# First scores among the last query projections, target rows normalised again by GpSimd, reciprocals spread by DMA, first output projection earlier

## The diff under test

In the first stage, TensorE issues the four score chunks of the first head between the projections of the last three target groups; these groups now share one pair of PSUM banks. The last source group's keys are stacked head by head with a semaphore for each (`stack_last`, `s_klast`), and the first head's queries are loaded ahead of the others. `PLACE` permutes the probability buffers. `ht_scr`, `scale` and `store_target` are gone: in the last stage raw `h_target` rows are loaded into `htin`, and `residual` on GpSimd normalises them again from kept moments. In the last stage the transposes and the spreading of reciprocals on TensorE are gone: `store_reciprocals` writes them to DRAM after each pair, `spread_reciprocals` reads them back over 32 partitions for each head, and GpSimd multiplies the context. `project_out(0)` and `project_out(1)` move up in TensorE's stream.

```diff
@@ TensorE
-            project(5, 0)
-            turn(6)
-            project(5, 1)
-            project(6, 0)
-            turn(7)
-            project(6, 1)
-            project(7, 0)
-            project(7, 1)
...
+            project(5, 0)
+            pe.wait_ge(s_tc, (LAST_SOURCE + 2) * DC)
+            pe.wait_ge(s_lo, (LAST_SOURCE + 1) * DC)
+            for g in range(NG - 1):
+                pe.wait_ge(s_kst[g], 16 * 3 * HG)
+            pe.wait_ge(s_q0, 64)
+            keys_ready(0)
+            scores(0, 0)
+            turn(6)
+            project(5, 1)
+            scores(0, 1)
+            project(6, 0)
+            scores(0, 2)
+            turn(7)
+            project(6, 1)
+            scores(0, 3)
+            project(7, 0)
+            project(7, 1)
+            turn_probs(0, 0, 0)
...
-            pe.wait_ge(s_mx, NPAIR * PCH)
-            pe.wait_ge(s_hsel, 1)
-            pe.wait_ge(s_den, 2 * GB // 2)
-            turn_rden(0)
-            turn_rden(1)
             turn_probs(TRIPS, -1, 3)
+            project_out(0)
             context(TRIPS, -2)
-            spread(0)
...
-            project_out(0)
-            spread(1)
+            project_out(1)
             context(TRIPS, -1)
             sum_parts(TRIPS, -1)
             drained()
-            pe.wait_ge(s_den, NPAIR)
-            turn_rden(2)
-            turn_rden(3)
-            project_out(1)
             turn3(0)
             pe.wait_ge(s_sumc, NPAIR * DC)
             for g in range(NG):
                 ffn1(g)
-                if g + 2 < NG:
-                    spread(g + 2)
@@ VectorE
+            masked_min(0, 0)
+            low(5, (0,))
+            shift(6)
+            masked_min(0, 1)
+            low(5, (1,))
+            masked_min(0, 2)
+            low(6, (0,))
+            shift(7)
+            masked_min(0, 3)
+            low(6, (1,))
+            low(7)
+            copy_full(0, 0, 0)
...
-                    dve.wait_ge(s_hts, 16 * NG)
                     dve.wait_ge(s_tp, DC * len(STEPS))
...
-                    dve.wait_ge(s_htin, 16 * (g + 1))
+                    dve.wait_ge(s_res, tb + 1)
                     dve.scalar_tensor_tensor(hid[:, j, :], hid[:, j, :], nmaskf[:, tb:tb + 1], htin[:, j, :],
                                              ALU.mult, ALU.add).then_inc(s_h2, 1)
+                if g == 0:
+                    copy_full(TRIPS, -1, 4)
+                    denominators(TRIPS, -1)
@@ GpSimd
+            def residual(g, js=range(GB)):
+                k = TARGETS[g]
+                pool.wait_ge(s_w1, 16)
+                pool.wait_ge(s_htin, 16 * (g + 1))
+                for j in js:
+                    pool.tensor_scalar(htin[:, j, :], htin[:, j, :], mv_h[:, k, j, 0:1], rstd_h[:, k, j:j + 1],
+                                       ALU.subtract, ALU.mult).then_inc(s_cen, 1)
+                for j in js:
+                    pool.wait_ge(s_cen, GB * g + j + 1)
+                    pool.tensor_tensor(htin[:, j, :], htin[:, j, :], s1_row[:], ALU.mult).then_inc(s_res, 1)
...
+            def normalise(g):
+                w = DC * GT // NORM_PIECES
+                pool.wait_ge(s_cin[g], 16)
+                pool.wait_ge(s_rsp[g], 16 * H)
+                for k in range(NORM_PIECES):
+                    c, at = k * w // GT, slice(k * w % GT, k * w % GT + w)
+                    pool.tensor_tensor(cins[g][:, c, at], cins[g][:, c, at], rsps[g][:, c, at],
+                                       ALU.mult).then_inc(s_cn, 1)
...
             body(TRIPS - 1, True)
+            normalise(NG - 2)
...
             norm3(0)
+            residual(1)
             for g in range(NG):
                 gelu_low(g)
                 if g + 1 < NG:
                     norm3(g + 1)
                 add_x(g)
+                if g == 0:
+                    normalise(NG - 1)
+                if g + 2 < NG:
+                    residual(g + 2)
@@ DMA queue
-                    sp.dma_start(htin[:], rows(ht_scr, g + 1)).then_inc(s_htin, 16)
+                    sp.dma_start(htin[:], rows(h_target, g + 1)).then_inc(s_htin, 16)
+                if g == 0:
+                    sp.wait_ge(s_dst, 16 * NPAIR)
+                    spread_reciprocals(NG - 1)
```

More of the change, by code:

```diff
@@ L60 @@
 PR = 4
+PLACE = (0, 1, 3, 2)
 MR = 16
@@ L97, in program @@
         htin = sb("htin", [P, GB, D])
+        s1_row = sb("s1_row", [P, D])
+        mv_t = sb("mv_t", [P, 2 * NG, GB, 2])
+        rstd_t = sb("rstd_t", [P, 2 * NG, GB])
+        wo = sb("wo", [P, DC, D])
+        rows2 = sb("rows2", [P, 3, D])
         ident = sb("ident", [P, P])
         part_sel = sb("part_sel", [P, HD])
-        head_sel_r = sb("head_sel_r", [H, D], F32R)
         minhalf = sb("minhalf", [P, MR])
@@ L105, in program @@
         half_neg = sb("half_neg", [P, GB])
-        nmask_i = sb("nmask_i", [NB, P], I32)
-        nmask_r = sb("nmask_r", [NB, P])
-        bias_r = sb("bias_r", [5 * DC, P])
+        nmask_i = wo[0:NB, 0, 0:P].bitcast(I32)
+        nmask_r = wo[0:NB, 0, P:2 * P]
+        bias_r = wo[0:5 * DC, 1, 0:P]
         bias_c = sb("bias_c", [P, 3 * DC])
@@ L123, in program @@
         spare = probT[:, 1, :, :].rearrange("p b t -> p (b t)")
-        s1_bc = spare[:, 0:D]
-        wqkv = spare[:, D:D + 3 * DC * D].rearrange("p (w c n) -> p w c n", w=3, c=DC)
-        ofs = D + 3 * DC * D
+        wqkv = spare[:, 0:3 * DC * D].rearrange("p (w c n) -> p w c n", w=3, c=DC)
+        ofs = 3 * DC * D
         wo_early = spare[:, ofs:ofs + DC * D].rearrange("p (c n) -> p c n", c=DC)
@@ L145, in program @@
         ofs = 12 * GB
[L146 to L149, removed]
+        mv_x = small_f[:, ofs:ofs + NS * GB * 2].rearrange("p (k b s) -> p k b s", k=NS, s=2)
+        ofs += 2 * NS * GB
+        eps_x, var_h, root_h, mean_r, nbias_h, nmean_x = (
             small_f[:, ofs + a * NS * GB:ofs + (a + 1) * NS * GB].rearrange("p (k b) -> p k b", k=NS)
-            for a in range(7))
+            for a in range(6))
+        mv_h, rstd_h = mv_t[:, :, :, :], rstd_t[:, :, :]
         w12 = mask[:, 0, :, :]
@@ L161, in program @@
         w1l, w2h, w2l = (kst[:, h, :] for h in range(3))
-        W1L_HEAD, W2H_HEAD, W2L_HEAD = range(3)
+        W1L_HEAD, W2H_HEAD, W2L_HEAD, HID_HEAD = range(4)
+        NORM_PIECES = 2 * DC
         hidTh, hidTl = (k1[:, 3 * N + s * DC * GT:3 * N + (s + 1) * DC * GT].rearrange("p (c n) -> p c n", c=DC)
@@ L166, in program @@
                       for s in range(2))
-        rdT = q1[0:H, 1, :].rearrange("p (g s n) -> p g s n", g=2, s=2)
+        rsps = [hid_place.bitcast(F32) for hid_place in (hidTh, hidTl, hidTh)]
         w1h_c, w1l_c = (w.rearrange("p (c f) -> p c f", c=DC) for w in (w1h, w1l))
@@ L174, in program @@
         cins = [cin0[:], cin1[:], cin2[:], cin_rest]
+        rsps.append(probT[:, :, :, :].rearrange("p b s t -> p (b s t)")[:, DC * GT:2 * DC * GT].rearrange(
+            "p (c n) -> p c n", c=DC))
         m1 = mask[:, 1, :, :].rearrange("p a n -> p (a n)")
-        s2_bc = m1[:, 0:D]
-        b2_bc = m1[:, D:2 * D]
-        bo_bc = m1[:, 2 * D:3 * D]
+        s2_bc, b2_bc, bo_bc = (rows2[:, k, :] for k in range(3))
         hid = m1[:, 1024:2048].rearrange("p (b d) -> p b d", d=D)
@@ L198, in program @@
         s_rows = sem("mask_and_biases_loaded")
-        s_w1 = sem("ln1_loaded")
+        s_w1 = sem("ln1_scale_loaded")
         s_wq = sem("query_weights_loaded")
@@ L226, in program @@
         s_xn = sem("normalised")
-        s_sc = sem("scaled")
+        s_cen = sem("residual_normalised")
+        s_res = sem("residual_scaled")
         s_tp = sem("rows_transposed")
@@ L235, in program @@
         s_parts = [sem(f"parts_stored{r}") for r in range(FR + 2)]
-        s_kst = [sem(f"keys_stacked{g}") for g in range(NG)]
+        s_kst = [sem(f"keys_stacked{g}") for g in range(NG - 1)]
+        s_klast = [sem(f"last_keys_stacked{hh}") for hh in range(HG)]
         s_own = sem("keys_copied_in_own_quadrant")
@@ L242, in program @@
         s_qst = [sem(f"queries_stacked{b}") for b in range(2)]
-        s_hts = sem("targets_stored")
+        s_q0 = sem("first_head_queries_stacked")
         s_htin = sem("targets_loaded")
@@ L269, in program @@
         s_xr = sem("x_loaded")
[L270 to L274, removed]
         s_cn = sem("context_normalised")
+        s_dst = sem("reciprocals_stored")
+        s_rsp = [sem(f"reciprocals_spread{g}") for g in range(NG)]
         s_wo = sem("output_projected")
@@ L350, in program @@
         SOURCES = [k for k, (kind, _) in enumerate(STEPS) if kind == "s"]
+        TARGETS = [k for k, (kind, _) in enumerate(STEPS) if kind == "t"]
         LAST_SOURCE = SOURCES[-1]
@@ L389, in stored_until, with turn_bank @@
             return [len([q for q in QUERY_SLOTS[:n] if q == r]) for r in range(FR + 2)]
+        TURN_BANK = (0, 0, 0, 0, 0, 0, 4, 4)
+        PROJECTION_BANK = (2, 6, 2, 6, 2, 6, 6, 6)
         def projection(k, m):
-            return bank[(2, 6)[k % 2] + m]
```

(169 more changed lines are left out.)

57 lines of the change are left out of this document (12 added, 45 removed).

## What the kernel has to compute

```python
h  = relu(layernorm(x))
hs = ln1(h); ht = ln1(h_target)                  # rows masked by nodemask
q, k, v = ht @ Wq + bq, hs @ Wk + bk, hs @ Wv + bv
probs = softmax(where(adj != 0, q k^T / sqrt(32), -1e30))
ht = ht + mask(probs @ v @ Wo + bo)
ht = mask(ln2(ht))
out = x + ht + gelu(ht @ W1) @ W2
```

## Baseline

| | before |
|---|---|
| time, median of three runs | 690.9 us |
| time of the profiled execution | 690.33 us |
| its span | 688.6 us |
| TensorE busy | 661.1 us (96%) |
| VectorE busy | 550.2 us (80%) |
| ScalarE busy | 527.9 us (77%) |
| GpSimd busy | 253.7 us (37%) |
| mean granted TensorE clock, as a share of full speed | 0.992 |

### Profiler output for the unedited kernel

How to read it: one execution, slowest core, us unless ns; L and a number is a source line. 1 busy time by engine, 2 the same in 40 slices (tenths; PEclk the granted TensorE clock), 3 DMA queues, 4 the chain that set the end, 5 groups by cost and what they waited for, 6 DMA issues and landing times.

```text
span 688.6 us, 14888 instructions
## 1 busy us (share of the span) xinstructions
PE 661.1 (96%) x5638; PEld 505.7 (73%) x5638; DVE 550.2 (80%) x1035; ACT 527.9 (77%) x804; POOL 253.7 (37%) x390
## 2 busy tenths in 40 slices
PE   4999699999999999999999999999999998999998
PEld 2555477777777777777777777777777776888887
DVE  6976588888888888888888888888888877746632
ACT  3556489999899899989998998999899964442541
POOL 3679236205503530550263055026304321322231
PEclk9999799999999999999999999999999999999999
DMA  9969930150050005005100600510060013020210
GB/s 299 350 155 225 357 90 1 31 163 9 10 177 16 2 19 175 10 9 171 24 1 15 178 10 9 162 31 1 12 243 10 9 39 100 1 93 1 91 62 31
DMA packets 36529, 58.38 MB, mean 85 GB/s; under 512 B 2510, under 2 KB 27883, under 8 KB 34283
## 3 DMA queue, kind: packets, MB, share of 16 engines
q1 hardware_dynamic: 36458, 57.44, 27.4%
HBM read 40.65 MB, written 10.49 MB: 74 GB/s over the span
## 4 chain that ended last, share of the span: by engine, by line
PE 79%; POOL 7%; issue 5%; DVE 4%; DMA 3%; ACT 1%; SPq 1%; POOLq 0%; DVEq 0%
PE score L1340 17%; PE pv L1370 17%; PE trB L1358 12%; PE trC L1358 11%; PE trA L1358 10%; POOL kst L678 2%; PE score L1465 2%; POOL probT L638 1%; POOL probT L623 1%; DMA ht_scr<-probT 1%; PE trA L1384 1%; PE pv L1492 1%; DVE probT L933 1%; PE trA L1492 1%; DMA htin<-ht_scr 1%
## 5 line engine op out<-in xcount | busy, mean ns | idle before, releaser
L1084 DVE CUSTOM_DVE_ANT_0 prob<-score,mask 128x1024 f32<-128x1024 f32 x256 | 302.4, 1218 | 21.6 <-PE score L1340 21.6
L827 ACT ACTIVATE prob<-prob,minrow 128x2048 f32<-128x2048 f32 x128 | 256.2, 2001 | 7.6 <-POOL minrow L703 5.6
L1340 PE MATMUL score<-kst,qst 128*128 128x512 f32 x512 | 183.9, 441 | 2.2 <-DVE minhalf L1084 2.2
L703 POOL TENSOR_SCALAR minrow<-minhalf 128x1 f32<-128x1 f32 x128 | 37.2, 291 | 303.3 <-DVE minhalf L1084 261.1
L646 POOL TENSOR_SCALAR mask<-mask 128x256 f32<-128x256 int32 x112 | 120.9, 1079 | 9.0
L1370 PE MATMUL pv<-probT,vals 128*32 128x256 f32 x2048 | 123.8, 382 | 0.0
L1358 PE MATMUL trB<-ident,prob 128*128 128x128 f32 x704 | 108.7, 277 | 2.0 <-ACT prob L827 1.2
L1358 PE MATMUL trC<-ident,prob 128*128 128x128 f32 x704 | 107.8, 276 | 0.1
L1358 PEld LDWEIGHTS trB<-ident,prob 128*128 128x128 f32 x704 | 83.1, 141 | 28.5 <-issue 8.8
L1358 PE MATMUL trA<-ident,prob 128*128 128x128 f32 x640 | 97.5, 275 | 3.4 <-DVE probT L1062 1.8
L1358 PEld LDWEIGHTS trC<-ident,prob 128*128 128x128 f32 x704 | 83.8, 141 | 19.7 <-ACT prob L827 6.2
(11 more groups left out here) (162 smaller groups left out, 806.4 us busy)
## 6 DMA issues: line engine op xcount, KB each, us to landing
mask<-in_adj SPq DMA_DIRECT2D x8, 2048.0 KB, 9.8
qst<-parts_scr SPq DMA_DIRECT2D x32, 256.0 KB, 9.9
kst<-qst SPq DMA_DIRECT2D x48, 128.0 KB, 3.5
parts_scr<-mask SPq DMA_DIRECT2D x6, 512.0 KB, 6.7
ctx_scr<-csum SPq DMA_DIRECT2D x16, 128.0 KB, 2.0
mask<-in_L_gnn_W SPq DMA_DIRECT2D x2, 1024.0 KB, 6.3
htin<-ht_scr SPq DMA_DIRECT2D x4, 512.0 KB, 5.8
mask<-in_x SPq DMA_DIRECT2D x4, 512.0 KB, 3.9
```

The lines of the kernel that those rows point to most:

```text
L703: pool.tensor_scalar(minrow[:, t % (MR // 2):t % (MR // 2) + 1], minhalf[:, 2 * t % MR:2 * t % MR + 1], minhalf[:, (2 * t + 1) % MR:(2 * t ...
L827: act.activation(a, a, ACT.Exp, bias=minrow[:, t % (MR // 2):t % (MR // 2) + 1], scale=-1.0, accum_out=denrow[:, p % 2, c, h:h + 1]).then_ ...
L1084: dve.tensor_tensor_reduce(out=prob[:, (t + PR // 2) % PR, half * CH:(half + 1) * CH], in0=score[n % 2][:], in1=mask[:, p % 2, c, half * C ...
L1340: mm = pe.matmul(score[n % 2][:, k * GT:(k + 1) * GT], qst[:, p % 2, h, c * P:(c + 1) * P], kst[:, h, at:at + GT], start=True, stop=True)
```

## Timing with the edit

Slower: a run takes 3.1% more time than it did.

| | before | after |
|---|---|---|
| time, median, measured side by side | 691.39 us | 712.24 us (711.42 to 713.34) |
| time of the profiled execution | 690.33 us | 712.75 us |
| its span | 688.6 us | 710.9 us |
| TensorE busy | 661.1 us (96%) | 665.2 us (94%) |
| GpSimd busy | 253.7 us (37%) | 285.1 us (40%) |

The changed kernel is slower: the ratio is 1.0309, with a 95% interval of 1.0292 to 1.0326.

The account below looks back on a forecast made before the run. The prediction took TensorE to bound the loop and the FFN stage. From 690.9 us, 7.5 gained at the start and 4 at the tail, against 7.5 of stalls from GpSimd's work, gave about 687 us, range 682 to 693.

Parts of the forecast that it names:

- 2 to 3 us of stall in each group: Last stage, three FFN groups: TensorE stalls for low parts of the GELU queued behind GpSimd's residual work, 7.5 us in all.
- taken as 0.75 us: Last stage, GpSimd: estimated time of one scaling of floats in the residual work; the nearest, from integers, took 1.10 us.
- 3 to 5 were forecast: Last stage, each of three FFN groups: GpSimd's scalings and products delay VectorE by 3 to 5 us, its additions overlapped.
- The start: Before the loop: store wait removed, first minima moved and clock restored, together about -7.5 us.
- the store's wait: Start: the loop's first copy of probabilities no longer waits for the target rows to be stored, 5.5 us gained.
- the first minima moved between the projections: Start: the four first minima move between the last projections, about 1 us gained.
- the restored clock: Start: TensorE no longer runs at a granted clock of 0.50 and 0.82 until 90 us, another 1 us gained.
- The tail: After the loop: TensorE loses four spreads and four transposes of reciprocals, some 4 us of it on the path.
- the way to the first FFN product: Between the loop and the first FFN product: about 3 of the 4 us gained.
- Behind the first FFN product: Last stage after the first FFN product: about 1 of the 4 us gained.
- The other side: Scaling takes 1.10 us, start gains only 5.5, three stalls of about 4.5 outweigh gains: about 695 us; slower given 0.18.

## Afterwards

### Why the prediction was wrong

The changed kernel took 712.24 us against 691.39, 20.9 us more; forecast were 687, in a range of 682 to 693.

**The main cause: the residual on GpSimd, 23.6 us.** In each of three groups of the last stage GpSimd normalises the target rows again, between their landing and VectorE's addition. With this work left out, and the raw rows added, the kernel took 688.63 us: 712.24 - 688.63 = 23.6 us, or 7.9 us a group. With all of it kept, but loaded and done earlier, it took 688.93 us. So the work costs by where it stands. In the profiles, the three stretches from the start of the second FFN product to the first product of the next group took 71.8 us in the changed kernel and 45.6 us with the work left out. Of these 26.2 us, 17.9 us are idle time of TensorE; in the other 8.3 us it does the same products more slowly, which fits the low clock behind each gap (0.68 and 0.80 of full speed in the two stretches of 10 us around the first). Ahead of these three stretches the kernel without the work was 2.6 us slower in its profile, which leaves 23.6 us. No run changed the clock alone.

**The step that failed: "2 to 3 us of stall in each group".** The prediction named the mechanism: a longer way from landing to use, VectorE's low parts of the GELU queued behind it, GpSimd's too, and TensorE in need of both at once. It mis-sized the term by a factor of three, 7.9 us against 2 to 3, in four places.

- A scaling of one block of 128 rows was taken as 0.75 us although the nearest one in the profile before, from integers, took 1.10; it took 1.23. With about 0.8 for each product, the eight operations took 8.0 us.
- VectorE's additions did not overlap for nothing. Beside GpSimd one took a median of 939 ns, not the 476 before. In the first of the three groups the last addition ended 9.6 us after landing (586.96 to 596.59), where it had been 2.0 us (585.57 to 587.57): 7.6 us later, where 3 to 5 were forecast.
- Slack was assumed that was not there. With the scalings left out and only the four products kept, about 3 us of work, a group still cost 4.0 us (700.5 us in one execution, against 688.63).
- After each gap, of 4 to 6 us, TensorE came back at the low clock, and the prediction charged no clock there.

**The start: 7.5 us forecast, 2.7 gained.** The prediction counted the store's wait, the first minima moved between the projections, and the restored clock. The 5.5 us wait for the store of target rows did go, and so did the low clock behind it. But GpSimd now copies the last keys ahead of its last row statistics; ScalarE waits 3.7 us for those, and the next queries' high parts stand behind in its stream. Their low parts, the shifts and the next projection follow, TensorE idles 4.1 us, and its clock falls to 0.55 in the stretch from 64 to 70 us. With ScalarE's order alone changed, the high parts first, the kernel took 706.83 us, 5.4 us less: that and the 2.7 make 8.1 us. So the 7.5 us were there to be had; the prediction argued from VectorE's list in the new order and left out ScalarE's wait.

**The tail: 4 us forecast from transposes and spreads taken off TensorE, about nothing gained.** With the residual's work left out, the last stage took as long as before, from the start of the loop's third-last set of context products to the end 135.9 us against 136.2. Of this, the way to the first FFN product took 27.4 us instead of 28.2, a gain of about 1 us where 3 were forecast. In the changed kernel the second output projection stands ahead of the last context product; VectorE waits 3.8 us for the last sum, TensorE idles 1.57 us ahead of the transposes, where it had no gap, and its clock reads 0.83 from 570 to 580 us where it read 1.00. From the waits and the timeline of the changed kernel:

```profile
DVE csum L1154 <- PE trA L1426: 3.8, 1, 3.8
```

```profile
573.63 1.87 PE L1524 MATMUL score<-ident,vals 128*128 128x128 f32 x8 [1.57 <-ACT vals L968]
```

Behind the first FFN product, with the residual's work left out, nothing of the 1 us that was forecast shows: 108.5 us to the end against 108.0. The first FFN product of the first group took 13.6 us there, partly at the low clock, against 11.4 in the next group. This part was not isolated by a run.

**The other side.** The prediction's way to a slower kernel, 695 us, named a part of the cause, a full-price scaling, and stopped at stalls of 4.5 us a group; 7.9 were measured.

### What to carry to other kernels

Work that is moved to an idle engine was priced here by the slack between its input and its first reader, not by the engine's busy share (37% here): ask when the input lands, what stands behind the work in that engine's own stream, and what stands behind the reader's wait. When an operand has to be transformed after landing, load it one step earlier into a buffer that is already dead; here that, with the work moved forward in GpSimd's stream, turned 23.6 us into nothing measurable (688.93 us against 688.63 without the work), with all the work kept. After reordering one engine's stream, walk the others' streams for an operation that now waits at their head, as the 3.7 us on ScalarE did.

### What the runs showed of the hardware

- On GpSimd, a scaling of 128x256 floats by two per-partition columns (a subtraction and a multiplication in one instruction) took a median of 1230 ns, a product of two such tiles 744 ns: the form with one tile as input was the slower. The Trainium skill, GPSIMD Engine Reference, section 4.1 Engine selection, says that operations with one input run at about line rate there and those with two at about half of VectorE's speed. The trace does not agree in order for this two-step form, and the measurement decides.
- VectorE's addition with two operands in SBUF took a median of 476 ns before and of 939 ns in the three groups where GpSimd's products and low parts ran beside it. With the residual's work done earlier the median was 480 ns again. The Trainium skill, SBUF — State Buffer, section SBUF: two separate sides, says that VectorE and GpSimd share one pair of ports as an exclusive lock when VectorE's operation has two inputs in SBUF and GpSimd's reads SBUF, so that one waits out the other. These numbers agree in direction.
- TensorE came back at the lower of its two clocks, 1.2 GHz instead of 2.4, from an idle time of 6.1 us in the last stage, where a 128x256 product took 0.41 us instead of 0.28, and from one of 4.1 us at the start, where the granted clock read 0.55 from 64 to 70 us. Without that second idle time the same stretch read 1.00.
